# Decoder layer: chunk statistics in separate loop iterations, residual and last normalization inside the loop's end

### Which function is being tuned?

```python
def _L0_ffn_ref(x, phi, W, b):
    B, M, D = (4, 512, 256)
    N, P = (64, 32)
    logits = jnp.einsum('bmd,dnp->bmnp', x, phi)
    dispatch = jax.nn.softmax(logits, axis=0)
    bsz, m, n, p = logits.shape
    combine = jax.nn.softmax(logits.reshape(bsz, m, n * p), axis=-1).reshape(bsz, m, n, p)
    slots = jnp.einsum('bmd,bmnp->bnpd', x, dispatch)
    y = jnp.einsum('bnpd,nde->bnpe', slots, W) + b[None, :, None, :]
    out = jnp.einsum('bnpd,bmnp->bmd', y, combine)
    return out
x = _layernorm(x + _L0_attn_ref(x, ...))
x = _layernorm(x + _L0_xattn_ref(x, ctx_1024, ...))
x = _layernorm(x + _L0_ffn_ref(x, L0_ffn_phi, L0_ffn_W, L0_ffn_b))
```

### What was edited?

Each chunk's statistics had been made in two places: all maxima at the end of the iteration that follows the chunk's last logits, all sums at the end of the iteration of its last group of exponentials. They are now five parts in different iterations (MAX_AT, DIFF_AT, FACTOR_AT, SCALE_AT, SUM_AT), and VectorE runs its parts in `between`, ahead of the low half of the first expert product; the group maxima and sums and the low half of phi move there too. The row maxima of a chunk get two buffers, the dispatch weights come two iterations later (D_LAG), and the ring of logits grows from 25 to 27 quads.

The code behind the loop is gone. For each quad of the last chunk, the residual is added one iteration after its last output product, the squares are summed by ScalarE one later, then come the variance (with GpSimd's reciprocal root), the normalization and the store, each one iteration later. The residual rows come in through a part of the ring of logits that is free by then.

```diff
@@ -259,7 +259,7 @@
-        RINGQ = 25
+        RINGQ = 27
...
-        f_chunkmax, f_rowmax, f_newmax, f_rowdiff = (carve([B]) for _ in range(4))
+        f_rowmax, f_newmax, f_rowdiff = (carve([B]) for _ in range(3))
+        f_chunkmax = carve([2, B])
...
-        E_LAG, D_LAG = GQ + 1, NQ + 6
+        E_LAG, D_LAG = GQ + 1, NQ + 8
         S_LAG, Y_LAG, C_LAG, O_LAG = D_LAG + 1, D_LAG + 2, D_LAG + 2, D_LAG + 3
...
-        W_FIRST, W_EVERY, PHI_AT = 9, 3, 6
+        W_FIRST, W_EVERY, PHI_AT = 10, 3, 10
+        MAX_AT, DIFF_AT, FACTOR_AT, SCALE_AT, SUM_AT = (NQ + n for n in (2, 3, 4, 6, 7))
...
+        def chunk_at(t, offset):
+
+            return (t - offset) // NQ if t >= offset and (t - offset) % NQ == 0 and (t - offset) // NQ < NCH else None
...
+        ring_start = ffn_start + NALL % RINGQ * Q4 * P
+        used[0] = ring_start
+        RES = 4
+        res_ring = carve([RES, Q4, D])
+        n_rsum, n_total, n_negmean, n_squares, n_veps, n_rstd = (carve([NQ, Q4]) for _ in range(6))
...
+        ADD_AT, SQUARE_AT, VAR_AT, NORM_AT, STORE_AT = (NALL - NQ + O_LAG + n for n in range(1, 6))
+        T_LAST = NQ + STORE_AT
+
+        def final_at(t, offset):
+
+            return t - offset if 0 <= t - offset < NQ else None
...
-            sp.wait_ge(sig["f_combine"], NALL)
-
-            for g in range(NQ):
-                if g >= 4:
-                    sp.wait_ge(sig["f_added"], Q4 * (g - 3))
-                sp.dma_start(res_ring[:, g % 4], scratch_x2[g * Q4:(g + 1) * Q4].rearrange("b s d -> s b d")).then_inc(sig[f"f_res{g % 4}"], DMA)
-            for g in range(B // NORM_GROUP):
-                sp.wait_ge(sig["f_normed"], NORM_GROUP * (g + 1))
-                sp.dma_start(out[g * NORM_GROUP:(g + 1) * NORM_GROUP].rearrange("b s d -> s b d"),
-                                 acc[:, g * NORM_GROUP:(g + 1) * NORM_GROUP, 0:D]).then_inc(sig["out_stored"], DMA)
-            sp.wait_ge(sig["out_stored"], DMA * (B // NORM_GROUP))
+                k = final_at(t, ADD_AT - 2)
+                if k is not None:
+                    if k == 0:
+                        sp.wait_ge(sig["f_combine"], RES_FREE)
+                        sp.wait_ge(sig["f_d_shifted"], RES_FREE)
+                    if k >= RES:
+                        sp.wait_ge(sig["f_added"], Q4 * (k - RES + 1))
+                    load_rows(k)
+                k = final_at(t, STORE_AT)
+                if k is not None:
+                    sp.wait_ge(sig["f_normed"], Q4 * (k + 1))
+                    sp.dma_start(out[k * Q4:(k + 1) * Q4].rearrange("b s d -> s b d"), acc[:, k * Q4:(k + 1) * Q4, 0:D]).then_inc(sig["out_stored"], DMA)
...
+            def squares_of(k):
+
+                act.wait_ge(sig["f_negmean"], k + 1)
+                for j in range(Q4):
+                    if Q4 * k + j > 1:
+                        act.wait_ge(sig["f_squares"], Q4 * k + j - 1)
+                    nc.scalar.activation(norm_junk[:, j % 2], acc[:, Q4 * k + j, 0:D], ACT.Square, bias=n_negmean[:, k, j:j + 1],
+                                         accum_out=n_squares[:, k, j:j + 1]).then_inc(sig["f_squares"], 1)
+
             phi_hi(0)
-            for t in range(T_END):
+            for t in range(T_LAST):
+                k = final_at(t, SQUARE_AT)
+                if k is not None:
+                    squares_of(k)
...
-                if t % NQ == 0 and 0 < t <= NALL:
-                    act.wait_ge(sig["f_diff"], t // NQ)
+                n = chunk_at(t, FACTOR_AT)
+                if n is not None:
+                    act.wait_ge(sig["f_diff"], n + 1)
                     nc.scalar.activation(flat(f_factor), flat(f_factor), EXP).then_inc(sig["f_factor"], 1)
...
-                        nc.scalar.activation(f_keep[:, (t // NQ - 1) % 2], f_rowdiff, EXP).then_inc(sig["f_keep"], 1)
+                    if n:
+                        act.wait_ge(sig["f_rowdiff"], n)
+                        nc.scalar.activation(f_keep[:, n % 2], f_rowdiff, EXP).then_inc(sig["f_keep"], 1)
...
-
-            for g in range(B // NORM_GROUP):
-                act.wait_ge(sig["f_negmean"], g + 1)
-                for b in range(g * NORM_GROUP, (g + 1) * NORM_GROUP):
-                    if b:
-                        act.wait_ge(sig["f_squares"], b)
-                    nc.scalar.activation(norm_junk[:, b % 2], acc[:, b, 0:D], ACT.Square, bias=n_negmean[:, b:b + 1],
-                                             accum_out=n_squares[:, b:b + 1]).then_inc(sig["f_squares"], 1)
...
-                nc.vector.reduce_max(f_chunkmax[:, k * Q4:(k + 1) * Q4], logits[:, l % RINGQ], AX.X).then_inc(sig["f_chunkmax"], 1)
-                if k % GQ == GQ - 1:
-                    j = k // GQ
-                    dve.wait_ge(sig["f_max4"], l + 1)
-                    if c:
-                        dve.wait_ge(sig["f_e_shifted"], (c - 1) * NQ + (j + 1) * GQ)
-                    nc.vector.reduce_max(f_group_max[:, j], f_max4.rearrange("p q n -> p n q"), AX.X).then_inc(sig["f_group_max"], 1)
+                nc.vector.reduce_max(f_chunkmax[:, c % 2, k * Q4:(k + 1) * Q4], logits[:, l % RINGQ], AX.X).then_inc(sig["f_chunkmax"], 1)
+
+            def group_max(l):
+
+                c, j = l // NQ, l % NQ // GQ
+                dve.wait_ge(sig["f_max4"], l + 1)
+                if c:
+                    dve.wait_ge(sig["f_e_shifted"], (c - 1) * NQ + (j + 1) * GQ)
+                nc.vector.reduce_max(f_group_max[:, j], f_max4.rearrange("p q n -> p n q"), AX.X).then_inc(sig["f_group_max"], 1)
...
+
+            def factor_differences(c):
+
...
-                if j == GROUPS - 1:
-                    dve.wait_ge(sig["f_group_sum"], (c + 1) * GROUPS)
-                    dve.wait_ge(sig["f_factor"], c + 1)
-                    nc.vector.tensor_tensor(f_factor, f_factor, f_group_sum, ALU.mult).then_inc(sig["f_scaled"], 1)
-                    dve.wait_ge(sig["f_scaled"], c + 1)
-                    nc.vector.reduce_sum(f_sum, f_factor.rearrange("p j n -> p n j"), AX.X).then_inc(sig["f_sum"], 1)
-                    dve.wait_ge(sig["f_sum"], c + 1)
-                    if c >= 2:
-                        dve.wait_ge(sig["f_dispatch"], (c - 1) * NQ)
-                    nc.vector.reciprocal(f_rsum[:, c % 2], f_sum).then_inc(sig["f_rsum"], 1)
+
+            def scaled_sums(c):
+
+                dve.wait_ge(sig["f_group_sum"], (c + 1) * GROUPS)
+                dve.wait_ge(sig["f_factor"], c + 1)
+                if c:
+                    dve.wait_ge(sig["f_sum"], c)
+                nc.vector.tensor_tensor(f_factor, f_factor, f_group_sum, ALU.mult).then_inc(sig["f_scaled"], 1)
+
+            def chunk_sum(c):
+
+                dve.wait_ge(sig["f_scaled"], c + 1)
+                if c:
+                    dve.wait_ge(sig["f_rsum"], c)
+                nc.vector.reduce_sum(f_sum, f_factor.rearrange("p j n -> p n j"), AX.X).then_inc(sig["f_sum"], 1)
+                dve.wait_ge(sig["f_sum"], c + 1)
+                if c >= 2:
+                    dve.wait_ge(sig["f_dispatch"], (c - 1) * NQ)
+                nc.vector.reciprocal(f_rsum[:, c % 2], f_sum).then_inc(sig["f_rsum"], 1)
+
+            def between(t, l, e):
+
+                if l is not None and l % GQ == GQ - 1:
+                    group_max(l)
+                if e is not None and e % GQ == GQ - 1:
+                    group_sums(e)
+                for offset, part in ((MAX_AT, chunk_maxima), (DIFF_AT, factor_differences), (SCALE_AT, scaled_sums), (SUM_AT, chunk_sum)):
+                    c = chunk_at(t, offset)
+                    if c is not None:
+                        part(c)
+                n = phi_at(t - 1)
+                if n is not None:
+                    phi_lo(n)
...
+            def add_rows(k):
+
+                dve.wait_ge(sig["f_acc"], Q4 * (NALL - NQ + k + 1))
+                rows = slice(Q4 * k, Q4 * (k + 1))
+                if k == 0:
+                    dve.wait_ge(sig["f_combine"], RES_FREE)
+                    dve.wait_ge(sig["f_d_shifted"], RES_FREE)
+                nc.vector.reciprocal(n_rsum[:, k], acc[:, rows, D:DA].rearrange("p b o -> p (b o)")).then_inc(sig["f_n_rsum"], 1)
+                dve.wait_ge(sig["f_n_rsum"], k + 1)
+                dve.wait_ge(sig[f"f_res{k % RES}"], DMA * (k // RES + 1))
+                for j in range(Q4):
+                    b = Q4 * k + j
+                    nc.vector.scalar_tensor_tensor(acc[:, b, 0:D], acc[:, b, 0:D], n_rsum[:, k, j:j + 1], res_ring[:, k % RES, j],
+                                                   ALU.mult, ALU.add, accum_out=n_total[:, k, j:j + 1]).then_inc(sig["f_added"], 1)
+                dve.wait_ge(sig["f_added"], Q4 * (k + 1))
+                nc.vector.tensor_scalar(n_negmean[:, k], n_total[:, k], -1.0 / D, None, ALU.mult).then_inc(sig["f_negmean"], 1)
+
+            def variance_of(k):
+
+                dve.wait_ge(sig["f_squares"], Q4 * (k + 1))
```

(102 more changed lines are left out.)

### Where does the old version spend its time?

How to read it: one execution, slowest core, us unless ns; L and a number is a source line. 1 busy time by engine, 2 the same in 40 slices (tenths; PEclk the granted TensorE clock), 3 DMA queues, 4 the chain that set the end, 5 groups by cost and what they waited for, 6 DMA issues and landing times.

```text
span 4495.3 us, 152428 instructions
## 1 busy us (share of the span) xinstructions
PE 3845.6 (86%) x50434; PEld 3108.0 (69%) x50434; DVE 3472.9 (77%) x10770; ACT 3463.3 (77%) x11325; POOL 2525.9 (56%) x2126
## 2 busy tenths in 40 slices
PE   4888888888888888875699999999999999999882
PEld 3666666666666666653588888888888888888771
DVE  4877777777777777775578888888888888788766
ACT  4988888888888888885477777777777777777764
POOL 1444444444444444444677677677766777777741
PEclk9999999999999999997899999999999999999996
DMA  1222222222222222222444444344444444444324
GB/s 53 71 75 67 75 69 70 74 65 75 64 75 67 73 68 74 72 66 81 150 127 140 129 136 132 124 140 133 134 124 131 130 142 134 129 130 128 104 67 159
DMA packets 544476, 455.99 MB, mean 101 GB/s; under 512 B 45504, under 2 KB 535744, under 8 KB 544064
## 3 DMA queue, kind: packets, MB, share of 16 engines
q1 hardware_dynamic: 544064, 450.28, 32.6%
HBM read 391.38 MB, written 33.55 MB: 95 GB/s over the span
## 4 chain that ended last, share of the span: by engine, by line
PE 41%; ACT 18%; issue 16%; DVE 15%; POOL 6%; ACTq 2%; DVEq 1%; SPq 1%; DMA 1%; POOLq 0%
PE bank_score_b L672 10%; ACT arena L774 7%; PE bank_score_a L685 5%; PE bank_score_s L724 5%; PE bank_turn L699 4%; ACT arena L783 4%; PE bank_value L573 3%; PE bank_score_b L669 2%; PE bank_turn L484 2%; PE bank_score_s L517 2%; PE bank_turn L493 2%; PE bank_score_a L534 2%; DVE arena L1271 2%; ACT arena L792 2%; POOL arena L1454 1%
## 5 line engine op out<-in xcount | busy, mean ns | idle before, releaser
L672 PE MATMUL bank_score_b<-arena 128*128 128x256 f16 x6144 | 831.4, 277 | 0.0
L774 ACT ACTIVATE arena<-arena 128x128 f32<-128x128 f32 x2048 | 799.0, 410 | 1.3 <-DVE arena L1033 1.1
L1381 POOL TENSOR_TENSOR arena<-arena 128x512 f32<-128x512 f32 x256 | 266.1, 1040 | 803.0 <-DVE arena L1067 803.0
L672 PEld LDWEIGHTS bank_score_b<-arena 128*128 128x128 f16 x6144 | 609.7, 99 | 73.3
L1271 DVE TENSOR_TENSOR arena<-bank_score_b,arena 128x512 f16<-128x512 f32 x512 | 351.7, 687 | 249.8 <-ACT arena L906 244.0
L906 ACT ACTIVATE arena<-bank_score_b 128x512 f16<-128x512 f32 x512 | 303.5, 593 | 307.0 <-PE bank_score_b L672 307.0
L1009 DVE TENSOR_TENSOR arena<-bank_turn,arena 128x256 f16<-128x256 f32 (+3 forms) x704 | 331.2, 492 | 217.4 <-ACT arena L762 216.9
L762 ACT ACTIVATE arena<-bank_turn 128x256 f16<-128x256 f32 (+3 forms) x704 | 303.3, 443 | 218.6 <-PE bank_turn L484 123.2
L685 PE MATMUL bank_score_a<-arena 128*128 128x128 f16 x6144 | 440.3, 223 | 3.3 <-DVE arena L1288 1.8
L724 PE MATMUL bank_score_s<-arena 32*128 32x257 f16 x3072 | 387.5, 271 | 53.4 <-DVE arena L1299 53.4
L699 PE MATMUL bank_turn<-arena 128*128 128x128 f16 x6144 | 395.1, 222 | 43.2 <-DVE arena L1211 27.3
(11 more groups left out here) (139 smaller groups left out, 11849.3 us busy)
## 6 DMA issues: line engine op xcount, KB each, us to landing
arena<-scratch_x2T SPq DMA_DIRECT2D x256, 512.0 KB, 4.7
arena<-scratch_x_parts SPq DMA_DIRECT2D x256, 512.0 KB, 3.9
arena<-in_mask_dram SPq DMA_DIRECT2D x256, 256.0 KB, 2.9
arena<-arena SPq DMA_DIRECT2D x1536, 16.0 KB, 1.8
arena<-in_x_dram SPq DMA_DIRECT2D x128, 128.0 KB, 2.7
arena<-in_w_ffn_dram SPq DMA_DIRECT2D x64, 256.0 KB, 4.2
arena<-in_ctx_dram SPq DMA_DIRECT2D x64, 128.0 KB, 2.6
scratch_x<-arena SPq DMA_DIRECT2D x64, 128.0 KB, 1.8
```

The costliest lines, as they stand in the source:

```text
L672: last = mm(dst, f_slT[:, y % 2, a, k, x_].rearrange("p b s -> p (b s)"), f_w[:, slot, p, k, x_, :], start=False, stop=k == DT - 1 and i == 2)
L774: last = nc.scalar.activation(c_prob[:, r, :], c_prob[:, r, :], ACT.Exp, bias=c_negmax[:, r:r + 1], scale=-1.0, accum_out=one(c_sum[:, st. ...
```

### How fast was the old version?

| what | us |
|---|---|
| time, median of 3 runs | 4509.82 (4499.0 to 4510.85) |
| the profiled execution: its own time | 4497.06 |
| the profiled execution: span of the trace | 4495.3 |
| busy TensorE matmul, VectorE, ScalarE, GpSimd | 3845.6, 3472.9, 3463.3, 2525.9 |
| 2360 to 2420: TensorE busy of 60 us, matmuls | 57.64, 960 |
| 4300 to 4330 (no logits any more): TensorE, VectorE, ScalarE busy of 30 us; matmuls | 26.22, 19.80, 20.19; 416 |
| 4400 to 4420: TensorE busy of 20 us | 11.92 |
| 4420 to 4495: TensorE busy | 0.00 |

### Did it help?

New time over old: 0.9759, so faster.

The changed kernel took 4397.82 us (median of 4 runs, 4394.81 to 4403.95), the kernel before 4509.21 us: a ratio of 0.9759, 95% interval [0.9741, 0.9777], about 110 us less. The profiled execution spans 4396.2 us.

What follows compares the result with a forecast made beforehand. It took the loop as held by TensorE and short hand-overs between TensorE, ScalarE and VectorE over one bank. 4510 - 93 + 6 + 3 = 4426 us; predicted 4425 us, between 4375 and 4475.

Steps and rivals of the forecast that it cites:

- the statistics of the chunks: Maxima and sums made per chunk in the mixture-of-experts loop: 6 of 12 us a chunk back, 15.5 x 6 = 93 us.
- the tail: Work after the last product: about 81 us go, about 84 come in the loop's drain, 3 us lost.
- The chunk ends: Iterations with a chunk's maxima or sums: they cost 5.7 + 6.4 = 12.1 us a chunk.
- the eight other iterations: A chunk's iterations without its maxima or sums: 62.0 us left of 136.2 us, 7.76 us each.
- the four iterations charged to the sums: Iterations from 3569.62 us on, with the chunk sums among them: 37.45 us for the four.
- The reading of the chain: Chain of waits at a chunk's end: 36.70 us for four iterations with the maxima, 37.45 for four with the sums.
- ScalarE's early wait for the differences: At a chunk's end: the new order takes this wait away; no size of its own, within the 93 us.
- the new place: Serial vector work put where VectorE waits for ScalarE anyway; no size of its own, within the 93 us.
- The lag: Two more iterations of lag in the loop: about 6 us of cost.
- slower iterations in the loop's end: Residual and squares in the drain: serial 5 us in some 12 iterations, 60 us, and some 8 for a slower clock.
- the last quad: Residual, squares and normalisation of the final quad at the loop's end: some 16 us.

### Why was the prediction right in the time and partly wrong in the reason?

Forecast were 4425 us, between 4375 and 4475; the kernel took 4397.8 us, 2.4% less than before. That it came within 28 us is in part luck, as two misses of opposite sign offset each other: the statistics of the chunks gave some 127 us instead of 93, and the tail cost 14.5 us instead of 3.

*The main cause.* VectorE ran rare work, the statistics of a chunk, in iterations and places where it stood ahead of results that TensorE waits for. The change puts it where it holds TensorE for less time. With the spreading alone, and the old tail, the kernel took 4381.4 us beside 4502.9 us: 121 us, more than the change as a whole gives. Three of its parts were run alone in the kernel before. The group maxima moved alone, from the head of the iteration to behind the low half for which the output product waits: 28.6 us. Phi's low half alone one iteration later, so that it doesn't wait for ScalarE's copy: 27.5 us. The chunk's sums alone out of the iteration of the last group sum: 37 us with the longer lag, 43 us without its cost. Together some 99 of 127 us (121 plus the lag's 5.6). The other 28 us are not run by themselves; the iterations point to the chunk's maxima, in whose two iterations 11.2 + 8.9 us pass on the mean before and 10.4 + 8.0 us after. Not run alone either was the move of phi and of the experts' weights to later iterations of the chunk (both 10, instead of 6 and 9).

*The chunk ends.* The step put 12.1 us of stall to the two ends of a chunk and hoped for 6 back, 93 us. 7.8 us a chunk came back, 116 us over 15 chunks. The size was low because two causes weren't in it: the eight other iterations were taken as undisturbed at 7.76 us, a remainder, while two of them hold a group maximum and take 8.7 us (the remainder came out low as the mean chunk of 136.2 us holds the short first one; in the others the eight take 64.8 us, not 62.0); and the four iterations charged to the sums hold phi's wait as well. The reading of the chain was right in where time is lost and wrong in the list of what loses it.

*Two of its mechanisms fell.* The step said that the new order takes away ScalarE's early wait for the differences. With the parts joined to two blocks, at the old place in VectorE's iteration, and ScalarE's exponential in the same iteration the kernel took 4397.2 us, with the exponential one iteration later 4403.7 us: taking that wait away gained nothing there. The step also said that the new place lets the work run where VectorE waits for ScalarE anyway. With the five parts in their new iterations but at the old place the kernel took 4387.5 us, no slower. Only for the group maxima does the place matter, and it is the head of the iteration that is bad, not the new place that is good. Nor does it matter much that the parts are five: joined to two they cost some 10 us, and the intervals overlap.

*Why the same block costs less elsewhere.* TensorE's timeline at the maxima (start us, us; idle before it and its releaser), first of the kernel before, then of the kernel with the parts joined to two at the old place:

```profile
3542.88 0.28 PE L669 MATMUL bank_score_b<-arena 128*128 128x256 f16 x1 [2.73 <-DVE arena L1288]
```

```profile
3469.94 0.28 PE L690 MATMUL bank_score_b<-arena 128*128 128x256 f16 x1 [1.44 <-DVE arena L1342]
```

In both TensorE waits for VectorE's low half behind the block. In the kernel before a group maximum of 1.06 us stood in the same iteration, and the block took 3.86 us (3537.68 to 3541.54) against 2.56 us (3466.04 to 3468.60) for the same instructions. The clock adds to it, but not by the length of the idle alone. Windows around two chunks' maxima in the kernel before, then around two in the changed kernel (window; us; busy time and count of TensorE, its weight loads, VectorE, ScalarE, GpSimd; granted clock, DMA share, GB/s):

```profile
3399.60:3405.60 6.00, 3.27 (x48) 2.96 (x47) 5.84 (x12) 3.07 (x8) 3.58 (x3) 1.00 0.51 161
3405.60:3409.60 4.00, 4.00 (x78) 3.42 (x79) 3.45 (x6) 3.23 (x7) 1.27 (x1) 1.00 0.09 28
```

```profile
3537.00:3543.00 6.00, 3.27 (x49) 2.96 (x47) 5.84 (x11) 3.07 (x8) 3.55 (x3) 1.00 0.52 166
3543.00:3547.00 4.00, 4.00 (x34) 3.16 (x36) 2.52 (x4) 1.75 (x4) 1.26 (x1) 0.57 0.05 17
```

```profile
3466.00:3470.00 4.00, 2.06 (x55) 1.65 (x54) 3.97 (x8) 2.85 (x8) 2.78 (x4) 1.00 0.27 93
3470.00:3474.00 4.00, 4.00 (x57) 3.81 (x56) 3.02 (x7) 1.99 (x4) 2.45 (x2) 1.00 0.19 35
```

```profile
3596.40:3600.40 4.00, 2.06 (x56) 1.66 (x55) 3.96 (x8) 2.83 (x8) 2.78 (x4) 1.00 0.24 82
3600.40:3604.40 4.00, 4.00 (x36) 3.45 (x34) 2.15 (x5) 1.18 (x2) 2.42 (x2) 0.57 0.00 0
```

Before, TensorE idles 2.73 us in either 6 us window; behind one the clock stays full, behind the other most of the next 4 us run at the lower of its two levels (1.2 of 2.4 GHz), 34 matmuls instead of 78. Changed, it idles 1.94 us in either, and again the clock stays in one and falls in the other. Behind the maxima it fell in 8 of 14 chunks before, where the iteration behind the block lasts 9.64 instead of 8.05 us, and in 4 of 14 after, where the iteration of the block lasts 11.53 instead of 9.89 us. Behind the chunk's sums it fell in all 14 before and in none after. If each fall costs the 1.6 us seen at the maxima, fewer falls are 2 us a chunk, an estimate, of the 7.8 us won. Why it falls in one chunk and not in the other no run shows. The Trainium skill, "TensorE: Matmul & The Clock Gate" (What's actually happening), has a gate with two levels that follows how busy the engine has been; the trace agrees on the two levels, six matmuls taking 0.66 or 1.28 us, while here both levels followed the same idle.

*The lag.* Two more iterations were put at 6 us; alone they measured 5.6 us.

*The tail.* The step had 81 us go and 84 come, 68 for slower iterations in the loop's end and 16 for the last quad: 3 us lost. The tail alone made the kernel 14.5 us slower, 4517.4 beside 4502.9 us. The mechanism is the one forecast: the residual, then the squares ahead of ScalarE's evictions, in series, with TensorE at a lower clock (0.79 to 0.87 in the changed kernel's windows of 30 us between 4230 and 4350). Mis-sized were the slower iterations. One iteration was sized well: 7.5 + 5 us and a twelfth of 8 us for the clock, that is 13.2 us, against 13.27 us in the changed kernel's chain of waits. But 14 iterations are longer, not 12, and in the trace of the kernel with the tail alone the last 16 steps from one accumulation to the next take 195.3 us against 117.5 before: 78 us more, not 68. After TensorE's last product come 16.6 us, where 80.8 us stood before. 78 + 17 - 81 = 14 us, the measured loss.

### What carries over to other kernels?

On an engine that runs in order, ask of each rare instruction what stands behind it and who waits for that: a reduce of 1.06 us every fourth iteration cost 28.6 us only because it stood ahead of a result that TensorE was waiting for. Tabulate the loop's iterations one by one before a mean is taken: the long ones name their causes, and two causes side by side can cost more than apart (the last group sum and the chunk's sum in one iteration: some 43 us). Look at all values of an iteration and not only at its median, which hid two lengths here. Work moved from behind a loop into its last iterations gains only if it doesn't enter the chain from one engine to the next; here it did, and 81 us of tail came back as 95.

### What did the runs show of the hardware?

Short VectorE instructions between SBUF operands take either about 0.2 us or over a microsecond, according to what GpSimd does. VectorE's and GpSimd's timelines of the changed kernel:

```profile
3467.33 0.22 DVE L1269 TENSOR_TENSOR arena<-arena 128x64 f32<-128x64 f32 x1
3467.58 1.14 DVE L1271 COPY arena<-arena 128x64 f32<-128x64 f32 x1
```

```profile
3467.32 1.35 POOL L1495 TENSOR_TENSOR arena<-arena 128x512 f32<-128x512 f32 x1 [1.05 <-ACT arena L966]
```

and of the kernel with the chunk's parts joined at the old place, where GpSimd's last instruction before ended at 3466.57:

```profile
3467.89 0.20 DVE L1271 COPY arena<-arena 128x64 f32<-128x64 f32 x1
```

```profile
3465.41 1.16 POOL L1498 TENSOR_TENSOR arena<-arena 128x512 f16<-128x512 f32 x1
```

The same copy of 64 columns takes 1.14 us and ends with GpSimd's instruction (3468.72 and 3468.67), or 0.20 us with GpSimd idle. The subtraction ahead of it, which starts with GpSimd's instruction (3467.33 and 3467.32), takes 0.22 us all the same. The longer duration is a large part of the difference between the blocks of maxima of 3.86 us in the kernel before and 2.56 us with the parts joined: in the kernel before the subtraction of 64 columns took 1.33 us beside a GpSimd instruction, in the other run 0.22 us. The Trainium skill, "SBUF — State Buffer" (SBUF: two separate sides), says that a VectorE instruction in a mode with two ports, or with two inputs in SBUF, and a GpSimd instruction share a pair of ports, which the one that starts first holds for its whole instruction; the copy that starts 0.26 us behind GpSimd's and ends with it agrees. No run here kept GpSimd away on purpose.
